# Stage seams of a six-stage transformer kernel: one barrier instead of two, semaphores that rest for a stage, and the root table loaded a stage earlier

### Which function is being tuned?

```python
x = x + 0.5 * fp4_ffn(layernorm(x))        # stage 1: weights and activations quantised to fp4 blocks
x = x + delta_attention(layernorm(x))      # stage 2: gated delta rule, 16 heads of 8
x = x + 0.5 * fp4_ffn(layernorm(x))        # stage 3: the weights of stage 1
x = x + 0.5 * moe_ffn(layernorm(x))        # stage 4: shared expert + top 1 of 8 experts
x = x + causal_attention(layernorm(x))     # stage 5: causal softmax, 16 heads of 8
x = x + 0.5 * moe_ffn(layernorm(x))        # stage 6: the weights of stage 4

def layernorm(x, eps=1e-5):
    m, v = mean(x, -1), var(x, -1)
    return (x - m) / sqrt(v + eps)
```

### Which lines change?

The second barrier is left out. The semaphores of a stage are cleared by GpSimd behind the block's own barrier, as before, but are taken back under a resting name and are released only when the next stage has ended, so that the next stage uses others. The root table's load leaves the layernorm's helper: the first stage has it in its own list, and the stages 1, 3, 4 and 5 have it near the end of ScalarE's list. Stage 2 gets none, as its last table on ScalarE is the root's already (it loads it near the end of its scan).

```diff
@@ class Kernel
+        self.resting = []
@@ in_stage
         stage(self, *args)
-        self.nc.clear_and_free_semaphores(self.stage_sems)
-        self.nc.all_engine_barrier()
+        done = self.stage_sems
+        for s in self.resting:
+            self.nc.release_semaphore(s)
+        self.nc.clear_and_free_semaphores(done)
+        self.resting = [self.nc.alloc_semaphore(name=f"resting_{s.name}", num=s.num) for s in done]
         self.stage_sems = None
@@ Norm
     def on_scalar(self, act):
-        act.preload_act_table(ACT.Sqrt)
         act.wait_ge(self.s_var, 1)
@@ fp4_ffn, ScalarE
                 if prepare:
                     prepare.rows_of(act, 1, a["w_up"])
                     delta.on_scalar(act)
+                    act.preload_act_table(ACT.Sqrt)
                 ln.on_scalar(act)
@@ moe_ffn, ScalarE
                     hidden_columns(j)
+                if out is None:
+                    act.preload_act_table(ACT.Sqrt)
```

### What does the profiler show before the change?

The page is one execution under the profiler, slowest core; times in us unless marked ns, Lnnn a source line. Parts: engine busy times, 40 slices in busy tenths (PEclk is TensorE's granted clock), DMA queues, the critical chain, the costliest instruction groups (busy, mean ns, idle before and its releaser), DMA issues. The chain is left out here.

```text
span 925.9 us, 16524 instructions
## 1 busy us (share of the span) xinstructions
PE 749.2 (81%) x6055; PEld 495.1 (53%) x6055; DVE 664.8 (72%) x1167; ACT 389.0 (42%) x702; POOL 381.8 (41%) x551
## 2 busy tenths in 40 slices
PE   0778987899989997778855977599999998985593
PEld 0455556788869985356533634244444443553462
DVE  7888878999977798889621348789999994371232
ACT  5224740111126502223601524078888888360251
POOL 3553017887871320444072536223333333107253
PEclk9999999999999999989976989589999999997697
DMA  3000000000000001400121123664000000012113
GB/s 84 0 1 1 1 0 1 2 1 1 1 1 2 1 1 27 145 1 1 46 49 18 41 72 112 175 114 77 10 9 9 9 10 10 7 46 52 18 41 113
DMA packets 33396, 30.28 MB, mean 33 GB/s; under 512 B 6598, under 2 KB 27654, under 8 KB 33318
## 3 DMA queue, kind: packets, MB, share of 16 engines
q1 hardware_dynamic: 29294, 22.19, 9.6%
q0 software_dynamic: 2944, 6.04, 2.8%
q10 hardware_dynamic: 1080, 1.00, 0.4%
HBM read 16.89 MB, written 10.35 MB: 29 GB/s over the span
## 5 line engine op out<-in xcount | busy, mean ns | idle before, releaser
L2267 DVE TENSOR_REDUCE blockmax<-c_bank 128x8 f32<-128x1024 f32 x144 | 173.2, 1220 | 21.6 <-PE c_bank L2398 17.4
L2328 ACT ACTIVATE PT<-c_bank 128x1024 f32<-128x1024 f32 x144 | 146.8, 1026 | 36.9 <-PE c_bank L2420 34.6
L2434 PE MATMUL c_bank<-PT,V 128*9 128x256 f32 (+1 forms) x1408 | 87.1, 345 | 3.7 <-ACT OT L2320 2.6
L2391 PE MATMUL c_bank<-KA,QA 48*128 48x128 bf16 (+3 forms) x608 | 60.6, 284 | 23.8 <-DMA KA<-PT 8.7
L2217 POOL TENSOR_SCALAR_AFFINE_SELECT PT<-PT 128x256 f32<-128x256 f32 x128 | 49.1, 406 | 70.0 <-ACT PT L2328 69.9
L1031 PE MATMUL sums<-prod,ident 128*128 128x128 f32 x512 | 66.4, 285 | 9.7 <-DVE prod L1104 8.9
L1031 PEld LDWEIGHTS sums<-prod,ident 128*128 128x128 f32 x512 | 61.0, 195 | 17.2 <-DVE prod L1104 13.6
L1575 POOL DMA_INDIRECT routed_results<-results_m,target_m x46 | 44.6, 970 | 61.3 <-DVE results_m L1833 58.2
L422 PE MATMUL gu_f<-gu_wT,xqT_f 128*128 128x352 f32 x128 | 51.2, 550 | 12.7 <-DVE h_f L341 10.4
L2420 PE MATMUL c_bank<-QA,KA 51*128 51x128 bf16 (+3 forms) x480 | 57.1, 301 | 0.8 <-DVE blockmax L2267 0.7
L1856 DVE TENSOR_TENSOR r_h_m<-r_silu_m,m_bank_m 128x256 f32<-128x256 f32 x46 | 19.4, 421 | 52.1 <-ACT r_silu_m L1756 52.1
(11 more groups left out here) (381 smaller groups left out, 1796.2 us busy)
## 6 DMA issues: line engine op xcount, KB each, us to landing
scaled_rows<-xs_m SPq DMA_DIRECT2D x8, 256.0 KB, 2.2
back_m<-routed_results SPq DMA_DIRECT2D x8, 256.0 KB, 3.7
qk_parts_dram<-PT SPq DMA_DIRECT2D x8, 256.0 KB, 2.8
qk_parts_dram<-PT SPq DMA_DIRECT2D x4, 384.0 KB, 3.5
QA<-qk_parts_dram SPq DMA_DIRECT2D x6, 256.0 KB, 4.6
KA<-qk_parts_dram SPq DMA_DIRECT2D x6, 256.0 KB, 6.4
m_gu<-in_rt_gate SPq DMA_DIRECT2D x1, 1024.0 KB, 6.3
m_gu<-in_rt_up SPq DMA_DIRECT2D x1, 1024.0 KB, 8.6
```

The lines of the kernel that those rows point to most:

```text
L2267: nc.vector.tensor_reduce(blockmax[:, h % 2, :, HALFQ * n:HALFQ * (n + 1)], slot_of((1, m)).rearrange("p b (n c) -> p b n c", c=P), AX.X, ...
L2328: nc.scalar.activation(PT[:, u % PRING, :, :], slot_of((0, u)), ACT.Exp, scale=SCALE).then_inc(s_pt, 1)
L2391: ins = nc.tensor.matmul(out[:, b, n * P:end * P], QA[at, h, PLACE[i] * P:(PLACE[i] + 1) * P], KA[at, h, spot * P:(spot + end - n) * P], s ...
L2434: ins = nc.tensor.matmul(O[32 * g:32 * g + DH + 1, f * P:f * P + n], V[:, b, j, h, :], PT[:, u % PRING, b, o:o + n], start=(a % len(VALUES ...
```

### What were the times without the change?

| | us |
|---|---|
| median of 3 runs | 884.07 (881.36 to 884.87) |
| span of the profiled execution | 925.9 |
| ScalarE table load, each | 1.283 |
| first and last table load of line 133 begin at | 7.0 and 810.6 |

### What was expected?

The prediction took a serial chain at the seams, each stage waiting for its layernorm's standard deviation, as the bound. Its terms, 3.3 + 1.4 + 0.25, gave about 5.0 us less: 879.0 us, range 874.5 to 882.8.

### What happened to the run time?

The edit saved 0.69% of the run time.

| | before | changed |
|---|---|---|
| median | 884.07 us (881.22 to 886.5, 7 runs) | 879.23 us (874.98 to 880.06, 7 runs) |
| ratio, 95% interval | | 0.9931 (0.9913 to 0.995) |
| span of the profiled execution | 925.9 us | 875.8 us |
| VectorE, ScalarE busy | 664.8, 389.0 us | 665.1, 387.7 us |

The medians differ by 4.84 us; the ratio makes it 6.1 us, between 4.4 and 7.7. The two spans must not be compared: the profiled execution of the kernel before had two stretches of some 20 us in stages 4 and 6 that its timed executions of 881 to 887 us cannot have had, and a second trace of it (the first experiment) has a span of 884.3 us.

What follows compares the result with a forecast made beforehand.

Steps and rivals of the forecast that it cites:

- The barrier, 3.3 us: At five seams, engines other than GpSimd start sooner without the second barrier, 3.3 us together.
- 0.6 to 0.8 us at five seams: At each of five seams, engines other than GpSimd start this much sooner once the second barrier is out.
- The table load, 1.4 us: At four seams the 1.28 us load leaves the path, VectorE's statistics set the root: 0.36 us each, 1.4 us.
- Nothing for the load at the seam before stage 5: Before the causal attention, moving the root table's load was counted as no gain.
- The end of the program, 0.25 us: At the very end GpSimd still has to clear, so only some 0.25 us go there.
- Nothing given back inside the stages.: Inside the stages no loss: GpSimd's work at a stage's front is not what its first matmuls wait for.
- The forecast slower case: TensorE's clock stays low one more 23 us stretch, costing some 10 us: 889 us; slower by over 0.5% given 0.06.

Runs made afterwards that it cites:

- the first experiment: The kernel before, with no edit, traced a second time: 885.97 us in one run, span 884.3 us.

### Why was the prediction right, and where it missed?

**The main cause.** The change is faster because the chain at the five seams between the stages, from the last work of one to the square root (the root) of the next layernorm, got shorter: 12.19 us in both traces of the kernel before (it was traced a second time, as its first profiled execution had two stretches of 20 us that its timed ones lack), 7.15 in the changed kernel. These 5.04 us stand against 4.84 us between the medians (884.07 and 879.23 us; the ratio, 0.9931, allows 4.4 to 7.7 us). Said before were 3.3 us for the barrier, 1.4 for the table load and 0.25 for the program's end, 5.0 in all, and a time of 879.0 us. Split by what changed, the 5.04 us are 3.49 of earlier start, 1.41 of table load that no longer sticks out and 0.14 of shorter statistics on VectorE. That the total came out to 0.1 us is in part luck: the end of the program gave nothing, a little more at the seams made up for it, and the single seams gave 0.63 to 1.31 us where 0.66 or 1.02 was counted. One run does not fit the seams alone: with only the table load moved they gave 1.39 us, and the time fell by 2.4 to 5.1 us (95% interval).

**The barrier, 3.3 us.** Right in size: with the second barrier alone taken out the seams fell to 9.00 us, by 3.19, and the kernel took 881.02 us where the kernel before took 884.55. Most of it was waiting for GpSimd: with a second barrier put back ahead of GpSimd's clearing of the semaphores, so that nobody waited for the clearing, only 1.38 us of the seams came back (the kernel took 880.67 us). But "0.6 to 0.8 us at five seams" was not so evenly spread: VectorE's first statistic came 0.64, 0.96, 0.28, 0.87 and 0.74 us sooner. The 0.28 us are those of the seam from stage 3 to 4. There the barrier at the block's own end lets go 0.3 us later once no second one follows, since GpSimd's two semaphore instructions of that barrier lie further apart. Changed kernel, then the one with the second barrier put back:

```profile
L318 POOLq EVENT_SEMAPHORE  x2: 17/17/17, 435.7 to 436.0; - x2
```

```profile
L319 POOLq EVENT_SEMAPHORE  x2: 17/17/17, 438.7 to 438.8; - x2
```

All three kernels without a second barrier show the wide gap (0.3 to 0.4 us) at this seam and all five with one the narrow (0.1 us at most); what makes GpSimd late there stays open.

**The table load, 1.4 us.** Right in mechanism and in size at the four seams counted. A load takes 1.28 us, and what it cost was only the part that stuck out behind VectorE's statistics: with the load alone moved, the seams fell by 1.39 us, to 10.80 (0.30 to 0.35 us at each of the four, 0.04 before stage 5). Behind the barrier's removal the same move was worth more: from 9.00 to 7.15 us, 1.85. So the two parts alone add up to 4.58 us and together give 5.04. On ScalarE the load is followed at once by the root: in the kernel with the barrier alone removed the load ends at 784.18 and the root begins at 784.20. The Trainium skill's page "ScalarE: Activation LUTs" (section "What ACT_TABLE_LOAD costs") gives 1283 ns for the load and some 1380 ns for a drain beside it, at every switch to a different table set. The trace agrees with the first figure, 1283 ns for every load; the second does not show here, where 0.02 us lie between load and root, and the measurement decides.

**Nothing for the load at the seam before stage 5.** This step missed, in the good direction: that seam gave 1.21 us, the most but one, where 0.66 was counted. In the kernel before, the statistics there took 1.16 us in place of 0.87, beside a long GpSimd memset, so the load and the statistics ended together and moving the load alone gave 0.04 us. With the barrier alone removed the statistics were short, but the load ended 0.65 us behind them, so the seam gave 0.58. Only both changes together reach 1.21. Timeline of the kernel before, first trace:

```profile
556.80 0.94 POOL L2159 MEMSET c_ones<- 3x1024 bf16 x1 [11.41 <-POOLq L92]
...
557.25 0.52 DVE L128 TENSOR_SCALAR mean_c<-ln_tmp_c 128x16 f32<-128x16 f32 x1
557.33 0.44 DVE L129 TENSOR_TENSOR ln_tmp_c<-ln_tmp_c 128x16 f32<-128x16 f32 x1
```

and of the changed kernel:

```profile
528.24 0.18 DVE L132 TENSOR_SCALAR mean_c<-ln_tmp_c 128x16 f32<-128x16 f32 x1
528.32 0.17 DVE L133 TENSOR_TENSOR ln_tmp_c<-ln_tmp_c 128x16 f32<-128x16 f32 x1
...
528.57 0.94 POOL L2166 MEMSET c_ones<- 3x1024 bf16 x1 [11.20 <-POOLq L1551]
```

The two slow VectorE instructions end at 557.77, as the memset does at 557.74. In the changed kernel GpSimd is still clearing, its memset starts 0.33 us after the mean, and the statistics keep to 0.87 us. So it is in all eight traces: 1.16 or 1.17 us in the four with the memset beside the mean, 0.87 in the four where it comes later. The price was paid at the first seam, where GpSimd's short memsets (89.45 us on) now fall beside the mean (`mean_d`), which takes 0.42 us where it took 0.21; that seam gave 0.80 us and not the 1.0 counted. Changed kernel:

```profile
89.51 0.42 DVE L132 TENSOR_SCALAR mean_d<-ln_tmp_d 128x16 f32<-128x16 f32 x1
...
89.60 0.31 POOL L709 MEMSET to_row<- 128x256 f32 x1
```

The Trainium skill's page "SBUF — State Buffer" (section "SBUF: two separate sides") says that a GpSimd instruction and a VectorE instruction in a two-port mode share a pair of ports, which the one that starts first holds to its end while the other blocks. The ends 557.74 and 557.77 agree with that, and so do 89.91 and 89.93 at the first seam; in which mode the VectorE instructions ran no trace here shows, and no run took the memset away.

**The end of the program, 0.25 us.** This term failed. GpSimd's clearing begins 0.9 us before the end in both kernels (883.4 of 884.3 us in the second trace of the kernel before, 874.9 of 875.8 us in the changed one). The last barrier is gone, but the last stage's semaphores, chosen around those that rest, are cleared in three pieces, each behind a drain instruction of its own. GpSimd's clearing at the end of the changed kernel:

```profile
L95 POOLq DRAIN  x3: 59/86/105, 874.9 to 875.5; - x3
L95 POOLq EVENT_SEMAPHORE_RANGE_CLEAR  x3: 68/196/217, 875.1 to 875.6; - x3
```

and of the kernel before, second trace:

```profile
L91 POOLq DRAIN  x1: 157/157/157, 883.4 to 883.4; - x1
L91 POOLq EVENT_SEMAPHORE_RANGE_CLEAR  x1: 412/412/412, 883.5 to 883.5; - x1
```

**"Nothing given back inside the stages."** Half right. GpSimd's work at a stage's front does count where its memsets fall beside VectorE's statistics (0.2 us at the first seam). Past the root nothing was given back that the traces show steadily, but stage 3 was not left alone. From its root to its last work it took 72.9 to 73.1 us in the four traces in which the engines wait for the clearing, and 70.7 to 71.4 us in the four in which semaphores rest. The longer stage shows in VectorE's wait for ScalarE's gate values (`silu_f`). The chain of waits of VectorE in stage 3 (line waited for: us in total, times, longest), second trace of the kernel before:

```profile
DVE h_f L341 <- ACT silu_f L508: 4.9, 4, 2.4
```

and the changed kernel:

```profile
DVE h_f L344 <- ACT silu_f L511: 2.8, 3, 1.3
```

ScalarE in turn waits for a group of eight gate and up matmuls on TensorE, in the second trace of the kernel before

```profile
384.20 4.23 PE L422 MATMUL gu_f<-gu_wT,xqT_f 128*128 128x352 f32 x8
```

and in the changed kernel

```profile
381.00 2.53 PE L425 MATMUL gu_f<-gu_wT,xqT_f 128*128 128x352 f32 x8
```

The first runs at a granted clock of 0.59, a mix of 2.4 and 1.2 GHz; TensorE had been idle for 2.76 us ahead of the transposes in front of it. The second runs at 1.00, 2.4 GHz, and the idle time there was 1.83 us. In all eight traces the group starts 16.5 us behind the stage's root, so nothing ahead of it is faster or slower; it takes 4.22 or 4.23 us in the four with the longer stage and 2.53 us in the four with the shorter. So the group, slower by 1.7 us, can account for most of the 2 us. Why the clock is lower there stays open: the guess that TensorE's idle time before the group decides was tried with one matmul without use more or less ahead of it, and fell (slow behind 2.00 us, fast behind 2.67 us). How much of the 2 us reaches the timed runs is open too: the medians need no more than the seams' 5.04 us, the ratio's 6.1 us leave room for it.

**The forecast slower case**, one more stretch of the lower clock for 10 us, did not come: the mean granted clock is 0.945 in the changed kernel's trace and 0.943 in the second trace of the kernel before.

### What carries over to other kernels?

A barrier behind a clean-up can cost mostly the clean-up, here 2.1 of 3.5 us: ask who is waited for, and let that engine do its work while the others go on, with resources that the next stage doesn't use. A table load on the path is worth only what sticks out behind the work that runs beside it, here 0.30 to 0.35 us of 1.28 at four seams; read both ends, not the load's length. What sticks out depends on what else is removed: two changes on one chain can give more together (5.04 us) than apart (4.58). Add up the seams by themselves, from the last work to the first result that everything needs: here they were steady to 0.02 us from trace to trace while whole executions of one kernel differed by 7 us.

### What did the runs show of the hardware that was not expected?

- Beside a memset of GpSimd on three partitions (0.94 us), two small VectorE operations on 16 elements a partition took 0.52 and 0.44 us, and 0.17 to 0.18 us where the memset came later; they ended 0.03 us after it.
- Clearing the last stage's semaphores cost more in more pieces: one range took 0.41 us behind one drain of 0.16 us; the same work in three ranges took 0.48 us behind three drains of 0.25 us in all.
- A barrier of all engines with nothing in front of it cost 0.28 us a seam in the mean, 0.33 or 0.34 at four seams. At the seam from stage 3 to 4 it cost only 0.04 us (0.86 against 0.82 us to VectorE's first statistic), because without it the block's own barrier let go 0.3 us later there.
